# Attention layer of a two-layer graph network: gather buffers given back per message block, and the gathers' other waits on VectorE left out

### What is the reference?

```python
w_m = (efeat @ W_msg + b_msg).reshape(E, 16, 16)
w_a = (efeat @ W_attn + b_attn).reshape(E, 16, 16)
h_src = feat[src][:, :, None]
e1 = w_m * h_src
e2 = w_a * h_src
seg_max = segment_max(e2, dst)
ex = exp(e2 - seg_max[dst])
attn = ex / segment_sum(ex, dst)[dst]
ft = segment_sum(e1 * attn, dst)
return ft.sum(axis=1)
```

### Which lines change?

GpSimd no longer waits for the end of a whole window nor in `pace`. VectorE now counts `h_free` up once per message block, on the drain behind the block's two products with the gathered rows; GpSimd waits, ahead of every second half block, for the message block that last read the same place of `gath` two windows ago, and from half block 6 on for all blocks of that window. The edge features of a window are fetched after the first six half blocks of the window's own gathers, instead of after all gathers of the window before; `src_block` also moves from behind half block 1 to behind half block 5. The semaphore `scored` falls away.

```diff
                  "win_ready win_hot win_ps "
                  "passed tab_ready wraw_in wsplit win_iota loop_n loop_t "
                  "bst_ready blk_in tg0 tg1 l0_math n2_ready th_ready hnorm hnorm_out h2_early h2_ready h2_out "
-                 "scored start_ready src_in0 src_in1 ef_in idx_ready valid_in mold_ready m0_ready "
+                 "start_ready src_in0 src_in1 ef_in idx_ready valid_in mold_ready m0_ready "
                  "hg0 hg1 hl0 hl1 h_free efT_ps efT_sb w_ready w_free d_ready c_ready "
                  "sub_done exp_done q_ready q_free sum_done inv_ready sum_read fin out_done init").split()
         m = {n: sem("s_" + n) for n in names}
@@ -445,64 +445,51 @@
                 src_block(q)
 
             pool.wait_ge(m["h2_out"], 16 * GC)
-            cumb, before = pool.alloc_register("cumBg"), pool.alloc_register("beforeG")
-            pool.reg_mov(cumb, 0)
-            pool.reg_mov(before, 0)
-
-            def pace(k, b, done):
-                if b == 1:
-                    pool.wait_ge(m["scored"], done + 2)
-                elif b == 2:
-                    pool.wait_ge(m["scored"], done + 3)
-                elif b == 4:
-                    pool.wait_ge(m["d_ready"], k)
-                elif b == 6:
-                    pool.wait_ge(m["q_ready"], done + 1)
-                elif b == 8:
-                    pool.wait_ge(m["q_ready"], done + 3)
-                else:
+
+
+            upto0, upto1, upto2 = (pool.alloc_register(n) for n in ("upTo0", "upTo1", "upTo2"))
+            for r, n in ((upto0, 2 * MINB), (upto1, MINB), (upto2, 0)):
+                pool.reg_mov(r, n)
+
+            def block_free(b, gone, all_gone):
+                if b % 2:
                     return
+                pool.wait_ge(m["h_free"], gone + (b // 2 + 1) if b < MINH else all_gone)
                 pool.sem_inc(m["passed"], 1)
+
+            def own_rows(k, q):
+                pool.wait_ge(m["efT_ps"], k * (S // 8))
+                pool.sem_inc(m["passed"], 1)
+                edge_rows(q)
 
             with pool.Fori(0, pairs) as i:
                 for q in range(2):
                     k = 2 * i + q
                     _, nh = window(pool, k)
                     pool.wait_ge(m["idx_ready"], k + 1)
-                    pool.wait_ge(m["h_free"], k + 1)
                     pool.sem_inc(m["passed"], 1)
-                    done = pool.snap(before)
+                    gone, all_gone = pool.snap(upto2), pool.snap(upto1)
                     for b in range(MINH):
-                        if b in (1, 2, 4):
-                            if q:
-                                pace(k, b, done)
-                            else:
-                                with pool.If(i > 0):
-                                    pace(k, b, done)
+                        block_free(b, gone, all_gone)
                         gather(h2_d, hidx, q, b, HALF, hgath if b < EARLY else hlate)
-                        if b == 1:
-                            if q:
-                                next_ids(k + 1, 0)
-                            else:
-                                with pool.If(i > 0):
-                                    next_ids(k + 1, 1)
+                    if q:
+                        next_ids(k + 1, 0)
+                        own_rows(k, 1)
+                    else:
+                        with pool.If(i > 0):
+                            next_ids(k + 1, 1)
+                            own_rows(k, 0)
                     for b in range(MINH, NHW):
                         with pool.If(nh > b):
-                            if b in (6, 8):
-                                if q:
-                                    pace(k, b, done)
-                                else:
-                                    with pool.If(i > 0):
-                                        pace(k, b, done)
+                            block_free(b, gone, all_gone)
                             gather(h2_d, hidx, q, b, HALF, hlate)
-                    pool.reg_mov(before, cumb)
-                    pool.reg_add(cumb, cumb, blocks(nh))
-                    pool.wait_ge(m["efT_ps"], k * (S // 8) + (S // 8))
-                    pool.sem_inc(m["passed"], 1)
-                    edge_rows(1 - q)
+                    pool.reg_mov(upto2, upto1)
+                    pool.reg_mov(upto1, upto0)
+                    pool.reg_add(upto0, upto0, blocks(nh))
                     with pool.If(i > 0):
                         scatter(q)
             next_ids(2 * pairs + 1, 1)
+            own_rows(2 * pairs, 0)
             for q in range(2):
                 scatter(q)
             pool.wait_ge(m["out_done"], pairs * 32)
@@ -806,7 +793,7 @@
         def _(dve):
             V = nc.vector
 
-            for name, n in (("tbl_sb", 2), ("l0_math", 2), ("h_free", 2), ("efT_sb", 2), ("w_free", 2), ("q_free", RING)):
+            for name, n in (("tbl_sb", 2), ("l0_math", 2), ("h_free", 2 * MINB), ("efT_sb", 2), ("w_free", 2), ("q_free", RING)):
                 dve.sem_inc(m[name], n)
             V.memset(relW[:, RO:RO + D], 0.0)
             V.drain().then_inc(m["wzero"], 1)
@@ -1267,15 +1254,15 @@
 
                     scores(0)
                     scores(1)
-                    V.tensor_tensor(macc, score[:, q, 0:BLK, :], score[:, q, BLK:2 * BLK, :], ALU.max).then_inc(m["scored"], 2)
+                    V.tensor_tensor(macc, score[:, q, 0:BLK, :], score[:, q, BLK:2 * BLK, :], ALU.max)
                     dve.wait_ge(hlate[q], dve.snap(cum[q]) * (16 * HALF))
                     dve.sem_inc(m["passed"], 1)
                     with dve.Fori(2, nh // 2) as b:
                         scores(b)
-                        V.tensor_tensor(macc, macc, score[:, q, ds(b * BLK, BLK), :], ALU.max).then_inc(m["scored"], 1)
+                        V.tensor_tensor(macc, macc, score[:, q, ds(b * BLK, BLK), :], ALU.max)
                     with dve.If(odd > 0):
                         scores(last, 1)
-                        V.tensor_tensor(macc[:, 0:HALF, :], macc[:, 0:HALF, :], score[:, q, ds(last * BLK, HALF), :], ALU.max).then_inc(m["scored"], 1)
+                        V.tensor_tensor(macc[:, 0:HALF, :], macc[:, 0:HALF, :], score[:, q, ds(last * BLK, HALF), :], ALU.max)
                     edge_valid(k + 1, 1 - q)
                     tt(macc[:, 0:HALF, :], macc[:, 0:HALF, :], macc[:, HALF:BLK, :], ALU.max)
                     dve.wait_ge(m["mold_ready"], k + 1)
@@ -1297,7 +1284,7 @@
                         for s in range(halves):
                             times_h(prod[:, ds(par + HALF * s * IO, HALF * IO)].rearrange("p (s c) -> p s c", c=IO), b, s,
                                     th * 2 + nh + b * 2, 3 - halves)
-                        V.drain()
+                        V.drain().then_inc(m["h_free"], 1)
                         dve.wait_ge(m["exp_done"], tb + b + 1)
                         pr = prod[:, ds(par, n * IO)]
                         V.tensor_tensor(pr, pr, score[:, q, ds(b * BLK, n), :].rearrange("p s c -> p (s c)"),
@@ -1323,7 +1310,6 @@
                     with dve.If(odd > 0):
                         from_max(last, HALF)
                         messages(last, 1)
-                    V.drain().then_inc(m["h_free"], 1)
                     dve.reg_add(cumb, cumb, nb)
                     dve.reg_add(cumh, cumh, nh)
                     dve.reg_mov(gprev, g)
```

### What did one profiled run look like?

One profiled execution on the slowest core, in us unless ns is written; L12 is line 12 of the kernel. 1 busy time (PEld: TensorE's weight loads), 2 busy tenths in 40 slices (PEclk: granted clock), 3 DMA queues, 4 the chain that ended last, 5 costly groups with the idle time before them and its releaser, 6 DMA issues.

```text
span 6186.3 us, 57752 instructions
## 1 busy us (share of the span) xinstructions
PE 2771.2 (45%) x13599; PEld 1922.8 (31%) x13600; DVE 3377.7 (55%) x4115; ACT 1391.2 (22%) x1710; POOL 4127.4 (67%) x3718
## 2 busy tenths in 40 slices
PE   4620000000000000002777877787877777777777
PEld 1100000000000000001555555555555555555555
DVE  5222222221222212133777787878888878878776
ACT  5620000000000000001333332333323322322222
POOL 4456667666767776656666677767777767777761
PEclk9999999999999999999888888888898889888888
DMA  6931111111111111111111111111111111110100
GB/s 205 354 120 34 34 34 29 32 31 23 35 23 25 34 21 24 23 30 27 24 29 29 28 21 29 21 29 21 29 21 21 21 29 21 21 21 21 21 15 16
DMA packets 172707, 250.79 MB, mean 41 GB/s; under 512 B 69718, under 2 KB 126565, under 8 KB 166150
## 3 DMA queue, kind: packets, MB, share of 16 engines
q0 software_dynamic: 126352, 99.98, 9.2%
q1 hardware_dynamic: 45764, 147.97, 6.7%
q10 hardware_dynamic: 562, 2.52, 0.2%
HBM read 112.63 MB, written 136.62 MB: 40 GB/s over the span
## 4 chain that ended last, share of the span: by engine, by line
issue 23%; DVEq 21%; PE 21%; DVE 16%; POOL 9%; another core or an unknown queue 3%; DMA 2%; SPq 2%; ACT 1%; POOLq 1%; ACTq 0%
POOL gath L366 9%; PE psS L595 8%; PE psS L600 7%; DVEq L1300 6%; PE psW L589 5%; DVE stage L1259 4%; DVEq L1266 3%; DVE stage L1303 3%; SPq L268 2%; DVE arena L1259 1%; DVE work L829 1%; DVEq L1259 1%; DVEq L830 1%; DMA table<-stage 1%
## 5 line engine op out<-in xcount | busy, mean ns | idle before, releaser
L366 POOL DMA_INDIRECT gath<-h_dram,hidx x1695 | 2070.2, 1221 | 899.1 <-issue 569.0
L366 POOL DMA_INDIRECT gath<-table,blkidx x1648 | 1615.8, 980 | 530.2 <-issue 522.6
L583 PE MATMUL psT<-identb,stage 128*100 128x128 bf16 x2448 | 228.6, 253 | 2573.7 <-DVEq L1215 2558.5
L600 PE MATMUL psS<-stage,ident 128*128 128x256 f32 x3390 | 943.0, 435 | 170.5 <-DVE stage L1303 168.3
L583 PEld LDWEIGHTS psT<-identb,stage 128*100 128x100 bf16 x2448 | 206.5, 152 | 2608.8 <-DVEq L1215 2511.8
L595 PE MATMUL psS<-arena,ident 128*128 128x256 f32 x3390 | 839.8, 385 | 0.5 <-issue 0.5
L600 PEld LDWEIGHTS psS<-stage,ident 128*128 128x128 f32 x3390 | 714.7, 218 | 327.1 <-DVE stage L1303 208.9
L1259 DVE TENSOR_TENSOR arena<-psW,gath 128x768 f32 (+1 forms) x565 | 523.2, 952 | 498.5 <-PE psW L589 267.3
L589 PE MATMUL psW<-wst,stage 100*128 100x256 bf16 x3390 | 577.2, 290 | 281.2 <-DVE arena L1259 135.8
L595 PEld LDWEIGHTS psS<-arena,ident 128*128 128x128 f32 x3390 | 610.5, 193 | 72.2 <-issue 0.7
L763 ACT ACTIVATE arena<-arena 128x1536 f32<-128x1536 f32 (+1 forms) x294 | 421.5, 1434 | 930.7 <-DVE arena L1290 928.6
(11 more groups left out here) (240 smaller groups left out, 2494.6 us busy)
## 6 DMA issues: line engine op xcount, KB each, us to landing
table<-arena SPq DMA_DIRECT2D x128, 460.0 KB
ef<-arena SPq DMA_DIRECT2D x50, 805.7 KB
table<-stage SPq DMA_DIRECT2D x64, 460.0 KB
gath<-h_dram,hidx POOLq DMA_INDIRECT x1695
gath<-table,blkidx POOLq DMA_INDIRECT x1648
arena<-in_edge_attr SPq DMA_DIRECT2D x50, 257.8 KB
table<-arena SPq DMA_DIRECT2D x4, 345.0 KB
info<-info_dram POOLq DMA_DIRECT2D x2, 432.0 KB, 10.6
```

The source lines that it names most:

```text
L366: pool.indirect_dma_start(out=gath[:, q, s, :], out_offset=None, in_=rows, in_offset=bass.IndirectOffsetOnAxis(ap=idx[:, q, s:s + 1].bitca ...
L583: last = nc.tensor.transpose(psTb[0:KE, t % 2, j, 0:GP], efs[:, 8 * t + j, :], identb[0:GP, 0:GP])
L600: nc.tensor.matmul(psS[0:GP, IO:2 * IO], ident[0:GP, 0:GP], prod[:, c0:c0 + IO], start=False, stop=False)
```

### How fast was the old version?

| what | value |
|---|---|
| time, median of 3 (lowest, highest) | 5789.7 us (5782.48, 5790.03) |
| span of the profiled execution | 6186.3 us |
| busy in the span: PE, PEld, DVE, ACT, POOL | 45%, 31%, 55%, 22%, 67% |
| stretch 2900 to 4500 us, busy: PE, DVE, POOL | 1251.02, 1280.04, 1118.04 of 1600 us |
| stretch 4500 to 6100 us, busy: PE, DVE, POOL | 1247.31, 1302.47, 1119.57 of 1600 us |
| chain that ended last: issue, DVEq, PE, DVE, POOL | 23%, 21%, 21%, 16%, 9% |

### Did it help?

Change in run time: +0.3%.

| | before | after |
|---|---|---|
| time, median of 7 | 5785.65 us (5778.27 to 5798.72) | 5803.98 us (5798.86 to 5807.58) |
| ratio after / before | | 1.003, 95% interval 1.002 to 1.004 |

The change makes the kernel slower, by 18 us. The page of the kernel after: span, busy times, and the chain that ended last.

A forecast was written before the change was run, and what follows sets the result against it. It held that VectorE sets the attention layer's pace, TensorE close behind. From 5789.7 us it took 18 us, 13 us of "remote" stalls and some 5 us of drains, to reach 5772 us, range 5690 to 5825 us.

The forecast's parts named there:

- a small gain, 5772 us: Whole kernel: time falls from 5789.7 to 5772 us; chances faster 0.45, within 0.2% 0.30, slower 0.25.
- that GpSimd reaches six half blocks (18 gathers) of the next window "at about the same point": Attention layer, early in the scores: the moved fetch is issued about when it was before, so most stalls stay.
- Waits ended by "remote" as stalls from the fetch's landing: VectorE in the attention layer: 128.7 us, 2.2% of the time, put down to the edge-feature fetch landing, not late gathers.
- the 13 us of gain: VectorE's waits ended by "remote" in the attention layer: a tenth of them counted as gone, 13 us.
- the loss of 27 us that the prediction gave as the other side: Fetch landing among scores (3.6 us) instead of messages (2.0 us) in 17 windows: 27 us more, 5817 us; slower 0.25.
- The drain saved at each window's end, 5 us: VectorE at each window's end: the drain there is saved, some 5 us in all.
- Pacing (GpSimd's waits on the way for VectorE's progress) off the path: GpSimd's removed waits for VectorE, 319.7 us or 6.7 us a window: nearly all off the path, GpSimd being ahead.

### Why was the prediction wrong?

It forecast a small gain, 5772 us; the kernel became slower, 5803.98 us against 5785.65 us. Traces below are of the kernel after (span 5800.1 us) and, for the kernel before, of a second traced execution (span 5776.1 us); windows are the groups of 128 target nodes, numbered from 0.

**The main cause: the order of GpSimd's queue at the start of the attention layer.** The change put 18 gathers of window 1, and the fetch of the source numbers, ahead of the fetch of window 1's edge features. At the start GpSimd has little lead: before the change the fetch was issued 9.7 us ahead of its use (2676.28 to 2685.97 us), and it needs 6.2 us to land (2702.67 to 2708.89 us), so 3.5 us were to spare. After it was issued at 2702.67 us, 26.4 us later, and VectorE stood still for 22.34 us. Windows 0 and 1 together took 126.9 us instead of 102.8 us: 24.1 us, the sum of all other differences between the two traces being near zero. Two runs bound it from both sides. The kernel before with nothing but this order at its start was at a ratio of 1.0042 (1.0028 to 1.0055). The changed kernel with the old order of fetches in every window, and all else of the change, was at 0.9984 (0.9975 to 0.9993). Putting back only the first one or two fetches left 1.0027 and 1.0023, since the wait then fell on the next moved fetch, of 14.01 us, or on the next window, of 18.42 us: in windows 0 and 1, where GpSimd has not yet gained a lead, the gathers put ahead were paid for once, wherever the order changed.

The row of the fetch itself ends 0.95 us after its start, though VectorE is released 6.2 us after it. The Trainium skill, "Perfetto Trace Analysis", section "DMA Instruction — SWDGE (GPSIMD)", says that the profiler's end for such an instruction is the end of the making of descriptors and not that of the data's movement; this trace agrees, 0.95 us beside 6.2 us. When a fetch is moved, its landing has to be counted, not its row.

**The step that failed: that GpSimd reaches six half blocks (18 gathers) of the next window "at about the same point" as it issued the fetch before.** It was argued from the middle of the layer, around 4480 us, where GpSimd is ahead, and left the first windows out. In the middle it holds: for window 30 the fetch is issued 20.7 us ahead of its use in both kernels. At the start it was off by 26.4 us, and for windows 2 to 9 the fetch is issued 6 to 11 us ahead instead of 13 to 19 us, which is still about enough to land (waits of 1.43 us and 0.28 us for windows 2 and 3, none behind). The prediction had no term for a queue with so little lead. The first trace, stretched as it was, could have given one; its rows for window 1 of the fetch's issue and its use:

```profile
2889.34 0.94 POOL L411 DMA_INDIRECT stage<-ef,ebst  x1 [0.30 <-issue]
...
2909.07 0.33 DVE L1214 TENSOR_SCALAR stage<-iotaf,erem 128x48 bf16<-128x48 f32 x1
```

That is a lead of 19.7 us. With the fetch 26.4 us later and 6.2 us for it to land, an estimate from these rows is a wait of 13 us (26.4 + 6.2 - 19.7).

**Waits ended by "remote" as stalls from the fetch's landing: wrong.** They made 128.7 us in a trace whose span was 400 us longer than the measured times. In a second trace of the same kernel, with a span of 5776.1 us, there are none. They belonged to that one execution; both the 13 us of gain and the loss of 27 us that the prediction gave as the other side (these stalls moving from the second pass, the messages, into the first, the scores) were built on them. What ended them in that execution stays open. That the time ended on that other side, near its 5817 us and so inside the stated range, is luck and not by its mechanism: there were no such stalls to move.

**The drain saved at each window's end, 5 us: the wrong sign.** Without it and without any signal on the blocks' drains, 39 of windows 2 to 45 are as long as before, to 0.004 us on average, so nothing of the 5 us is seen. The signal moved from one drain per window to one per message block, and a signalled drain is not free: in the kernel before, a signal that nobody waits for, put on that drain, made a block 5.296 us instead of 5.253 us, 11.7 us over 294 blocks, and the time 1.0016 (1.0007 to 1.0025) of what it was. In the changed kernel windows 2 to 45 are 6.5 us longer in all; taking the signal out there gave back 2.1 us of it in the trace and nothing that the times resolve. But these sums are blurred by windows that come out at one of two lengths. In the 28 windows that keep their length (those that differ by less than 0.6 us between the two traces) taking the signal out gave back 0.17 us each; for 44 windows that makes an estimate of some 8 us of loss by the signal.

**Pacing (GpSimd's waits on the way for VectorE's progress) off the path: right but for the last windows.** The paced waits were 112.3 us in the second trace, beside the 319.7 us of the stretched one, and taking them out is seen to gain time only in the largest windows near the end. There VectorE waited 4.87 and 6.92 us for gathered rows in the second trace of the kernel before; after, these waits are gone and windows 46 to 48 take 237.8 us instead of 248.6 us. That is the change's gain, 10.8 us, without which the loss would be larger by as much. Apart from the stretched one, all three traces of kernels with pacing have such waits, 9.3 to 11.8 us in sum, and none of the five without it has one; whether the pacing or the giving back of buffers by whole windows made them was not separated.

Two things stay open: the 3.8 us that the end takes longer in the four kernels that fetch the last edge features behind the loop (69.2 us instead of 65.4 us from window 49's first running maximum on; 3.6 us of it lie behind the issue of the last output rows, 11.8 us to the end instead of 8.2 us), and why windows of one size come out at one of two lengths about 1 to 2 us apart, which blurs all sums over windows 2 to 45.

### What carries over to other kernels?

When work is reordered in the queue of one engine, look at its lead at both ends, not only in the middle: from the issue of each moved transfer to its first use, in the first windows. What is put ahead of it there is paid for, here once and nearly in full: 26.4 us later, 3.5 us of them to spare, made a wait of 22.34 us. And before waits are read from a profile, set its span beside the measured times: here a span 7% longer held 128.7 us of waits that a second trace of the same kernel doesn't have.

### What was unexpected of the hardware?

A semaphore signal on VectorE's explicit drain lengthened the gap ahead of the next instruction by 0.04 us (5.253 to 5.296 us a block), with nobody waiting for it. The Trainium skill, "VectorE: DVE Perf Modes", section "The DRAIN you can't avoid", reports for chained copies that a semaphore after each "costs nothing extra here"; for another case, a signal on an explicit drain instruction, the runs here measure a cost, 11.7 us over 294 of them.

GpSimd's gathers, 0.94 us each with 0.30 us between them, take up to 2.5 us while VectorE works on messages; the reverse, VectorE slowed by gathers, is not seen: its products with gathered rows take 949 to 953 ns on average in both kernels, and its weighing products 1.76 us next to a gather of 2.45 us as elsewhere.
